# Making the second phase's first operands inside the first phase, with another order of VectorE's copies and four groups of narrow matmuls

### Which function is being tuned?

```python
x = x + gnn(layernorm(x), adj, W, a)          # x: (16, 512, 128), adj: (16, 512, 512)
x = x + ffn(layernorm(x), ...)

def gnn(x, adj, W, a):
    h = x @ W
    e = leaky_relu((h @ a_src)[:, :, None] + (h @ a_dst)[:, None, :])
    p = softmax(where(adj > 0, e, -9e15))
    return elu(p @ h)

def ffn(x, ...):                               # 4 heads, 4 experts, width d = 32
    sx = x @ hl_w + hl_b                       # per head
    q, k, v = sx @ wq, sx @ wk, sx @ wv        # q per head and expert
    att = softmax(q @ k.T * d ** 0.5 + causal) @ v
    att = where(sx == 0, 0, att)
    mixed = sum_e(att_e * softmax(gate(att))_e)
    hn = layernorm(mixed + resid)              # resid: rows of sx, from batches 0 to 3
    y = layernorm(masked_mlp(hn) + hn)
    return y * softmax(y @ fgate)              # per head
```

### What was edited?

First, the keys, the values, the residual rows and the queries of heads 0 and 1 of batch 0 are made in the first phase: keys in turn 8, values and residual rows in turn 17, the two heads' queries in turns 18 and 19 (the first phase has turns 0 to 20). Their tiles and semaphores now live through both phases. The second phase starts at batch 0, not at a turn before it, and reads the features where they are kept, so the loads of `sxT` are gone. Second, VectorE's two copies of transposed probabilities stand after the last score and the negated maximum of the turn. Third, `values` and `sums` of a head stand in four groups between the units instead of six. Fourth, the mean of a layer norm is no longer scaled by an instruction of its own: the next instruction scales it.

```diff
 # first phase, SyncE, after the loads of all batches
+            sp.wait_ge(S["sxkeep"], NH)
+            for n in range(NH):
+                sp.dma_start(k["q1"][n:P:NH, :].bitcast(F32), k["sxT_all"][n:P:NH, n, :]).then_inc(sig["resid_in"], 16)
+            sp.wait_ge(sig["s2"], 1)
+            for i, part in enumerate((k["s1"], k["s2"], k["s1"])):
+                sp.dma_start(k["KS"][D * i:D * i + D, 0].bitcast(F32), part[:].bitcast(F32)).then_inc(sig["ks_in"][0], 16)
+            for n in range(2):
+                sp.wait_ge(sig["q2"], n + 1)
+                for i, part in enumerate((k["q1"], k["q1"], k["q2"])):
+                    sp.dma_start(k["QS_low"][D * i:D * i + D, n].bitcast(F32), part[:].bitcast(F32)).then_inc(sig["qs_in"][n], 16)
 # first phase; KEYS, RESID, QUERIES = B // 2, B + 1, (B + 2, B + 3)
 # GpSimd, start of the turn
+                if bt.num == KEYS:
+                    pool.wait_ge(S["x1"], bt.num - 3)
+                    nc.gpsimd.memset(k["KS"][KROWS:SROWS].bitcast(F32), 1.0).then_inc(sig["ones"], 1)
...
 # first phase, VectorE
-                if g.real():
-                    turn_copy(g, 2)
...
                 if s.real():
                     score(s, 2)
-                if g.real():
-                    turn_copy(g, 3)
-                if s.real():
                     score(s, 3)
                     negate(s)
+                if g.real():
+                    turn_copy(g, 2)
+                    turn_copy(g, 3)
...
+                if bt.num in QUERIES:
+                    n = QUERIES.index(bt.num)
+                    dve.wait_ge(sig["q1"], n + 1)
+                    nc.vector.tensor_tensor(k["q2"][:], b_ed[:], k["q1"][:].bitcast(F32), ALU.subtract).then_inc(sig["q2"], 1)
 # first phase, ScalarE, end of the turn
+                if bt.num in QUERIES:
+                    n = QUERIES.index(bt.num)
+                    act.wait_ge(sig["q"], n + 1)
+                    if n == 0:
+                        act.wait_ge(sig["resid_mm"], 1)
+                    else:
+                        act.wait_ge(sig["qs_in"][n - 1], 48)
+                    nc.scalar.activation(k["q1"][:], b_ed[:], ACT.Copy).then_inc(sig["q1"], 1)
 # first phase, TensorE, end of the turn
+                if bt.num in QUERIES:
...
+                    nc.tensor.matmul(b_ed[:], k["wqk"][:, n], k["KS"][0:KROWS, 0, n], start=True, stop=True).then_inc(sig["q"], 1)
 # second phase
-    FIRST, LAST = -1, B + 2
+    FIRST, LAST = 0, B + 2
...
-                if n == 3 and nx2.real():
-                    load_sx(nx2)
 # second phase, VectorE
-                ch.step(nc.vector.tensor_scalar(sm[:], sm[:], 1.0 / D, None, ALU.mult))
...
-                nc.vector.tensor_tensor(out, x, bcast(sm[:], 2, D), ALU.subtract).then_inc(out_sem, 1)
+                nc.vector.scalar_tensor_tensor(out=out, in0=bcast(sm[:], 2, D), scalar=-1.0 / D, in1=x,
+                                               op0=ALU.mult, op1=ALU.add).then_inc(out_sem, 1)
 # second phase, TensorE, between the units
-                    if u in (2, 4, 6):
-                        values(ending, u // 2)
-                    if u in (6, 7, 8):
-                        sums(ending, (3, 2, 0)[u - 6])
+                    if u == 4:
+                        values(ending, 1)
+                        values(ending, 2)
+                    if u == 6:
+                        values(ending, 3)
+                        sums(ending, 3)
+                        sums(ending, 2)
+                    if u == 8:
+                        sums(ending, 0)
```

More of the change, by code:

```diff
@@ L132, in build, with phase_gnn @@
             fn_g=sb("fn_g", [P, D]), fn_b=sb("fn_b", [P, D]),
-        )
+            QS_low=sb("QS_low", [SROWS, 2, NE, N], F32R),
+            KS=sb("KS", [SROWS, 2, NH, N], F32R),
+            V=sb("V", [P, 2, T, P]),
+            q1=sb("q1", [P, N], F32R), q2=sb("q2", [P, N], F32R),
+            s1=sb("s1", [P, N], F32R), s2=sb("s2", [P, N], F32R),
+            resid=sb("resid", [P, T, P]),
+        )
+        signals = {n: ctx.enter_context(nc.semaphore("f_" + n)) for n in
+                   ("q", "q1", "q2", "s1", "s2", "v", "V", "ones", "resid_mm", "resid")}
+        signals["qs_in"] = [ctx.enter_context(nc.semaphore(f"qs_in{n}")) for n in range(NH)]
+        signals["ks_in"] = [ctx.enter_context(nc.semaphore(f"ks_in{n}")) for n in range(2)]
+        signals["resid_in"] = ctx.enter_context(nc.semaphore("resid_in"))
         with ExitStack() as s1:
-            phase_gnn(nc, t, keep, s1)
+            phase_gnn(nc, t, keep, signals, s1)
         with ExitStack() as s2:
-            phase_ffn(nc, t, keep, s2)
-def phase_gnn(nc, t, k, stack):
+            phase_ffn(nc, t, keep, signals, s2)
+def phase_gnn(nc, t, k, sig, stack):
     def sb(name, shape, dt=F32):
@@ L185, in phase_gnn @@
              (("wv", D), ("w1", D), ("w2", D), ("gw", NH * NE))}
-    wq = sb("wq", [D, NH, NE, D])
+    wq = k["s2"][0:D].bitcast(F32).rearrange("p (n e d) -> p n e d", n=NH, e=NE)
     wk = sb("wk", [D, NH, D])
-    wqk2 = sb("wqk2", [D, NH, P], F32R)
+    wqk2 = k["q2"][0:D].rearrange("p (n c) -> p n c", n=NH)
     pick_dn = sb("pick_dn", [P, NH])
@@ L208, in phase_gnn @@
     COPIES = T // 2
+    KEYS, RESID, QUERIES = B // 2, B + 1, (B + 2, B + 3)
     def leaked(i):
@@ L227, in _ @@
                      (k["fn_gT"][:], t["fn_gT"]), (k["fn_bT"][:], t["fn_bT"]),
-                     (wq[:], t["wq"]), (wk[:], t["wk"]), (stage["wv"][:], t["wvT"]),
+                     (wq, t["wq"]), (wk[:], t["wk"]), (stage["wv"][:], t["wvT"]),
                      (stage["w1"][:], t["fc1T"]), (stage["w2"][:], t["fc2T"]), (stage["gw"][:], t["gate_wT"])]
@@ L290, in body @@
                 a, r, c = bt, bt.shift(-3), bt.shift(-4)
+                if bt.num == KEYS:
+                    pool.wait_ge(S["x1"], bt.num - 3)
+                    nc.gpsimd.memset(k["KS"][KROWS:SROWS].bitcast(F32), 1.0).then_inc(sig["ones"], 1)
+                    pool.wait_ge(sig["ones"], 1)
                 if a.real() or c.real():
@@ L398, in body @@
                     score(s, 2)
-                if g.real():
-                    turn_copy(g, 3)
-                if s.real():
                     score(s, 3)
                     negate(s)
+                if g.real():
+                    turn_copy(g, 2)
+                    turn_copy(g, 3)
+                if bt.num == KEYS:
+                    dve.wait_ge(sig["s1"], 1)
+                    nc.vector.tensor_tensor(k["s2"][:], k["sxT_all"][:, 0], k["s1"][:].bitcast(F32),
+                                            ALU.subtract).then_inc(sig["s2"], 1)
+                if bt.num == RESID:
+                    dve.wait_ge(sig["resid_mm"], 1)
+                    nc.vector.tensor_copy(k["resid"][:].rearrange("p t (n d) -> p t n d", n=NH),
+                                          b_ed[:].rearrange("p (t d n) -> p t n d", t=T, n=NH)).then_inc(sig["resid"], 1)
+                if bt.num in QUERIES:
+                    n = QUERIES.index(bt.num)
+                    dve.wait_ge(sig["q1"], n + 1)
+                    nc.vector.tensor_tensor(k["q2"][:], b_ed[:], k["q1"][:].bitcast(F32), ALU.subtract).then_inc(sig["q2"], 1)
             dve.wait_ge(x_in[0], 16)
@@ L437, in _ @@
             prod = b_pT[0:D, 0].rearrange("p (n e d) -> p n e d", n=NH, e=NE)
-            part1, part2 = (w.rearrange("p n (d e) -> p n e d", e=NE) for w in (k["wqk"][0:D], wqk2[:]))
+            part1, part2 = (w.rearrange("p n (d e) -> p n e d", e=NE) for w in (k["wqk"][0:D], wqk2))
             ch.step(nc.vector.tensor_copy(part1, prod))
@@ L504, in body @@
                     nc.scalar.activation(xn2T[:], b_x2[:], ACT.Copy).then_inc(S["xn2T"], 1)
+                if bt.num == KEYS:
+                    act.wait_ge(S["sxkeep"], 1)
+                    nc.scalar.activation(k["s1"][:], k["sxT_all"][:, 0], ACT.Copy).then_inc(sig["s1"], 1)
+                if bt.num == RESID:
+                    act.wait_ge(sig["v"], 1)
+                    nc.scalar.activation(k["V"][:, 0], b_h[:, :, 0:F], ACT.Copy).then_inc(sig["V"], 1)
+                if bt.num in QUERIES:
[6 more added lines that the diff above has]
+                    nc.scalar.activation(k["q1"][:], b_ed[:], ACT.Copy).then_inc(sig["q1"], 1)
             run_batches(body, FIRST, LAST)
@@ L579, in body @@
                     turn(b_x2, xn2[:].rearrange("p t f -> p (t f)")).then_inc(S["x2T"], 1)
+                if bt.num == RESID:
+                    pe.wait_ge(S["score"], B * T)
+                    pe.wait_ge(S["hs"], B)
+                    for i in range(T):
+                        ins = nc.tensor.matmul(b_h[:, i, 0:F], k["sxT_all"][:, 0, P * i:P * i + P], k["wv"][:],
+                                               start=True, stop=True)
+                    ins.then_inc(sig["v"], 1)
+                    pe.wait_ge(sig["resid_in"], 16 * NH)
+                    pe.wait_ge(S["z"], B * T)
```

(58 more changed lines are left out.)

9 lines of the change are left out of this document (1 added, 8 removed).

### What does the profiler show before the change?

How to read it: one execution, slowest core, us unless ns; L and a number is a source line. 1 busy time by engine, 2 the same in 40 slices (tenths; PEclk the granted TensorE clock), 3 DMA queues, 4 the chain that set the end, 5 groups by cost and what they waited for, 6 DMA issues and landing times.

```text
span 1331.9 us, 22282 instructions
## 1 busy us (share of the span) xinstructions
PE 1161.6 (87%) x7590; PEld 604.0 (45%) x7590; DVE 967.2 (73%) x2605; ACT 644.1 (48%) x1249; POOL 686.5 (52%) x615
## 2 busy tenths in 40 slices
PE   3877886369899999999999999999999999999952
PEld 2544443134444454545454544445454545454421
DVE  4777774156587878788887878787878787878642
ACT  2778775024454545454544445454545454545411
POOL 3466664112264654656555556464655645565553
PEclk9999998569899999999999999899989998999965
DMA  5333210484636365555647364636455655544000
GB/s 146 114 119 120 83 68 0 79 117 67 90 57 88 66 95 86 86 85 85 89 77 101 63 91 65 89 66 89 75 79 85 87 85 81 84 72 65 10 9 8
DMA packets 76833, 103.94 MB, mean 78 GB/s; under 512 B 8496, under 2 KB 35536, under 8 KB 76720
## 3 DMA queue, kind: packets, MB, share of 16 engines
q1 hardware_dynamic: 76720, 102.51, 46.2%
HBM read 21.36 MB, written 4.19 MB: 19 GB/s over the span
## 4 chain that ended last, share of the span: by engine, by line
PE 53%; DMA 11%; DVE 8%; issue 4%; ACT 2%; POOL 2%; SPq 2%; ACTq 0%; POOLq 0%; DVEq 0%
PE b_p L1163 12%; PE b_out L1200 9%; PE b_sum L1213 8%; PE b_p L1180 8%; DMA QS<-q 5%; DMA QS<-mrow 4%; PE b_tail L1297 3%; PE b_p L1183 3%; PE b_tail L1151 3%; PE b_p L1168 2%; DVE b_p L876 1%; DVE fx L962 1%; DVE minus_max L890 1%; PE b_tail L1271 1%; PE b_tail L1274 1%
## 5 line engine op out<-in xcount | busy, mean ns | idle before, releaser
L826 POOL TENSOR_TENSOR s_prob<-s_prob,s_prob_j 128x512 f32<-128x512 f32 x192 | 254.8, 1349 | 267.2 <-PE b_out L1200 262.1
L876 DVE CUSTOM_DVE_ANT_0 b_p<-b_p,causal 128x512 f32<-128x512 f32 (+1 forms) x512 | 317.2, 633 | 101.8 <-PE b_p L1163 99.1
L1163 PE MATMUL b_p<-KS,QS 96*128 96x512 f32 (+3 forms) x1024 | 339.7, 389 | 14.9 <-DVE s_row_max L876 8.0
L1141 ACT ACTIVATE s_prob_j<-b_p 128x512 f32<-128x512 f32 x384 | 223.3, 596 | 189.4 <-PE b_p L1180 135.6
L1180 PE MATMUL b_p<-QS,KS 98*128 98x512 f32 x640 | 286.0, 448 | 13.2 <-DMA QS<-mrow 12.3
L1163 PEld LDWEIGHTS b_p<-KS,QS 96*128 96x128 f32 x1024 | 177.1, 196 | 243.1 <-DVE s_row_max L876 100.6
L1141 ACT ACTIVATE s_prob<-b_p 128x512 f32<-128x512 f32 x256 | 152.7, 596 | 249.2 <-PE b_p L1180 174.2
L881 DVE TENSOR_REDUCE s_row_max<-b_p 128x2 f32<-128x512 f32 (+1 forms) x192 | 132.4, 690 | 69.4 <-PE b_p L1168 68.8
L1180 PEld LDWEIGHTS b_p<-QS,KS 98*128 98x128 f32 x640 | 127.4, 199 | 29.9 <-issue 16.6
L1200 PE MATMUL b_out<-s_prob_j,V 128*32 128x384 f32 (+2 forms) x1536 | 125.2, 399 | 4.0 <-ACT s_prob_j L1141 3.9
L812 POOL TENSOR_TENSOR rstd_b<-var_b,neg_half 128x16 f32<-128x16 f32 x16 | 46.6, 2910 | 117.0 <-DVE var_b L968 117.0
(11 more groups left out here) (159 smaller groups left out, 1863.8 us busy)
## 6 DMA issues: line engine op xcount, KB each, us to landing
QS<-q SPq DMA_DIRECT2D x192, 256.0 KB, 6.0
adj<-in_adj SPq DMA_DIRECT2D x16, 1024.0 KB, 5.4
KS<-s SPq DMA_DIRECT2D x48, 256.0 KB, 5.6
live<-live SPq DMA_DIRECT2D x64, 128.0 KB, 9.4
x_all<-in_x SPq DMA_DIRECT2D x16, 256.0 KB, 5.7
sxT<-sxT_all SPq DMA_DIRECT2D x16, 256.0 KB, 5.8
out<-fo SPq DMA_DIRECT2D x16, 256.0 KB, 5.8
QS<-mrow SPq DMA_DIRECT2D x64, 16.0 KB
```

The lines of the kernel that those rows point to most:

```text
L826: nc.gpsimd.tensor_tensor(to, to, prob_j[:, v - T], ALU.add).then_inc(S["added"], 1)
L876: nc.vector.tensor_tensor_reduce(out=src, in0=src, in1=k["causal"][:, N - width:N], scale=1.0, scalar=-3e38, op0=ALU.add, op1=ALU.max, acc ...
L1141: nc.scalar.activation(prob(h, v).rearrange("p e q -> p (e q)"), b_p2[:, v % 2], ACT.Exp, scale=SCALE).then_inc(S["p2_exp"], 1)
L1163: ins = nc.tensor.matmul(bank[:, i], QS[0:KROWS, h.n, e, P * tile:P * tile + P], KS[0:KROWS, h.bt.par, h.n, 0:width], start=(i == 0), stop ...
```

### How fast was the old version?

| what | value |
|---|---|
| median of 3 runs | 1329.55 us (1326.97 to 1336.63) |
| the profiled execution | 1333.65 us, span 1331.9 us |
| busy PE / DVE / ACT / POOL | 1161.6 / 967.2 / 644.1 / 686.5 us |
| span 230 to 260 us | PE busy 7.9 us of 30, granted clock 0.50 |
| span 350 to 420 us | PE busy 64.6 us of 70, granted clock 0.95 |

### What did the forecast say?

Latency was taken to bind between the phases, the prob-to-maximum loop in the first phase's turns, TensorE in the second's heads. 18 + 20 + 15 + 2 = 55 us off 1329.55 gave 1275 us, range 1256 to 1300.

### Did it help?

The edit saved 4.6% of the run time.

The kernel after takes 1266.45 us (1264.76 to 1270.78), against 1328.47 us before in the same comparison: a ratio of 0.954, with an interval of 0.950 to 0.958. The profiled execution took 1270.78 us, with a span of 1269.0 us.

The account below looks back on a forecast made before the run.

Parts of the forecast that it names:

- the three places: Between the phases, the first phase's steady turns and the second phase's steady heads: 18, 20 and 15 us off.
- the groups of narrow matmuls: Second phase's steady heads: entering a group costs TensorE 0.14 us; two fewer in 64 heads are 18 us, 15 counted.
- The order of VectorE's copies: First phase's steady turns: copies behind the maximum run under ScalarE's exponentials, 1.3 us a turn, 16 turns, 20 us.
- The handover: Between the phases: batch 0's chain moves into the first phase; of 24.7 us some 18 go, 6 us new cost.
- The missing loads and the shorter mean: Feature loads and mean scaling dropped: less load on engines that do not bind, 2 us.
- The way to the other side: Late copies delay next turn's matmuls, last turns wait for queries, groups starve VectorE: about 1345 us; slower, chance 0.02.

### Why was the prediction right, and where its terms were off?

The forecast was 1275 us in a range of 1256 to 1300; 1266.5 us was measured. The direction and the three places were right. The term that turned out largest, the groups of narrow matmuls, was put at half of what it gave. That the sum still came within 9 us is in part luck: undone one at a time, the parts give more than the whole change does.

- **The main cause is the four groups of narrow matmuls in the second phase.** With six groups put back, the kernel took 1296.6 us instead of 1266.5: 30.2 us, nearly half of the gain. The forecast had 15 us, from 0.14 us that entering a group costs. It took TensorE to be bound by its own work alone, and priced its busy time as if all of it ran at the full clock, though the stretch that it was read from (busy 64.6 of 70 us) had a granted clock of 0.95. The 30.2 us has two parts.
  - TensorE's own work: where SyncE issues a head's row maxima ahead of the batch's live masks, TensorE stands at the lower clock for only 3.4 us of the second phase, and there four groups are worth 11.5 us (1260.1 to 1248.6 us). TensorE's busy time fell by 2.0 us a batch, but 1.4 us of that turned into idle time, most of it waits for VectorE.
  - TensorE's clock, which the forecast left out, with the waits beside it: about 18.7 us. With six groups TensorE stood at 1.2 GHz, half its full clock, for 51 us of the second phase, with four for 20.5 us. By an estimate from half speed the difference costs 15 us, and TensorE's waits for row maxima were 3.2 us longer (11.0 against 7.8 us).
- What brings these stretches at the lower clock is shown by one edit. With six groups, eight of ten begin where TensorE waits for a head's row maxima (0.98 us in one of them), whose small DMA was issued behind the DMAs of the batch's live masks. With the row maxima issued ahead of the masks the half-clock time fell to 3.4 us with either number of groups, and six groups took 1260.1 us. Which wait starts a stretch is not settled: in the kernel after, three of six begin at a wait of 1.0 us for VectorE instead, and with four groups and the row maxima first that wait stands in each of 14 batches with one stretch behind it. Nor is it settled why four groups start fewer stretches while the masks are still ahead: in 52 heads the wait for row maxima fell from 7.3 to 5.2 us, and a wait for ScalarE's `fxT` in the tail of an earlier batch from 7.3 to 1.5 us.
- The 0.14 us itself: in the trace after, two sets that were 0.78 and 0.57 us in groups of their own take 1.21 us together. Over whole batches at the full clock TensorE's busy time fell by more, 0.25 us for each group taken out (2.0 us for eight). The Trainium skill, page "TensorEngine Tiling (Array Packing)", section "Key Properties", says that changing the tiling mode drains TensorE; it gives no price. The 0.14 us would fit, but no run here separates a drain from another cost of entering a group.
- **The order of VectorE's copies was sized about right, at 20 us.** With the copies put back between the scores the kernel took 1286.0 us, 19.6 us more, of which the traces place 15.6 us in the first phase; a steady turn took 12.32 us instead of 11.21: 1.11 us where 1.3 was forecast. One new cost stands in those turns: VectorE now meets GpSimd. The negated maximum takes 0.85 us instead of 0.17, and the instruction that makes `y` 1.53 instead of 0.68, each ending after a GpSimd instruction that was running. The Trainium skill, page "SBUF — State Buffer", section "Who interferes with whom", says that VectorE and GpSimd share a pair of ports, and that when VectorE runs in a mode that uses both ports whoever issues first holds the pair for its whole instruction and the other is blocked. The timeline agrees, with VectorE's ends at 81.14 and 83.24 us behind GpSimd's at 80.58 and 83.21 us. No run takes these collisions away, so it is not shown that they are what held the gain below 1.3 us.
- **The handover was sized about right, with its cost in the wrong place.** The forecast took 24.7 us of chain away and put 6 us of new cost into the last turns: 18 us net. Alone, with everything else put back, the handover gave 15.4 us (1312.1 against 1327.6 us). In the kernel after, the stretch between the phases shrank by 25 us with the longer last turns already counted (32.3 us from the last turn's maximum to the first scores, where the second phase's first DMA came after 27.7 us before). Not forecast was a cost in the middle: turns 8 and 9 took 7.3 us more than steady ones, as VectorE, in its fixed order, sat 3.52 us for ScalarE's copy of the keys. The two errors nearly cancel: 25.0 less 7.3 is 17.7 us. With that one subtraction a turn later the turns took 11.33 and 11.68 us, though the whole time moved by no more than its spread.
- **The missing loads and the shorter mean were put at 2 us.** With the loads put back the kernel took 3.0 us more, which is inside the spread of the runs. The mean was not tried alone.
- The way to the other side did not come: the matmuls that read the later copies did not hold up the next turn's, as the 11.21 us of a steady turn show. One piece of it, VectorE short of time beside the four groups, does show: in 52 heads of the kernel after TensorE waits 13.1 us for VectorE's reduction and 7.6 us for its weighting, instead of 0.6 and 0.5 us with six groups.
- The parts add up to more than the change: 30.2 + 19.6 + 3.0 us for three undone one at a time, and 15.4 us for the handover alone, are 68.2 us against 62.0 us between the medians. The terms are not independent; the half-clock time, for one, was 20.5 us after, 51.2 us with six groups and 41.0 us with the handover alone.

### What carries over to other kernels?

When TensorE looks 92% busy, split its time by granted clock before pricing its work: here two batches with the same instructions took 60.7 and 64.2 us, and the difference was the clock behind a wait of about a microsecond (not every such wait brings it). Look for the small transfer that a large one was issued ahead of: moving the 16 KB row maxima in front of four mask DMAs of 128 KB each was worth 36.5 us with six groups and 17.8 us with four. When work is moved into a pipeline with fixed orders, put each piece where its input has long been there; a wait of 3.5 us at the end of one engine's turn made two turns slow, by 7.3 us together.

### What was not expected of the hardware?

- A wait of TensorE of 0.98 us for a DMA (with other idle time of some tenths of a microsecond close by) was followed by a granted clock of 0.50 for several microseconds of full activity; in the kernel with four groups and row maxima first, with no waits for that DMA, one such stretch is left in 890 us. There TensorE still waits 1.0 us for VectorE in each of 14 batches, so the length of a single wait does not decide.
- VectorE's smallest instructions can be the ones that suffer: a negated maximum of 128x4 elements went from 0.17 to 0.85 us beside a GpSimd instruction, and to 3.16 us at worst where the copies stood between the scores and GpSimd was setting memory (3.51 us).
- With the masks issued behind the row maxima, the masks themselves landed sooner: with six groups a median of 3.2 us from issue instead of 9.5 us. They were then issued 8 us behind the queries' transfers and not 2 us, which may be the reason; no run tries it alone.
